# Splitting a one-hot sort on TensorE into 96 columns ahead of the first sums and 352 inside the convolution's turns

## The chip, the cores and the metric

One Trainium2 chip, one core. The metric is the device time of one launch in microseconds; runs of the kernel before gave 5640.47 to 5652.09 us, median 5641.47. Engines: PE (TensorE), DVE (VectorE), ACT (ScalarE), POOL (GpSimd) and SP (SyncE), each with an instruction queue of its own; DMAs are issued from the queues of SP, ACT and POOL.

## What is computed

A network over x (6250 nodes, 256 features) and 100,000 edges (src, dst), each layer with a residual:

```python
x = x + mlp0([layernorm(x), mean over src of edge_attr_64, u[0]])        # L0_gnn, 448 -> 512 -> 256
x = x + sum over 8 experts of softmax gate * expert(layernorm(x))         # L0_ffn, dense
x = x + tanh(batchnorm(segment_sum(edge_weight * (ln(x) @ ham)[src], dst)))  # L1_gnn, "convolution"
x = x + sum over the best 2 of 4 experts, gated by a graph attention      # L1_ffn
```

The gates of the last layer come from a graph attention over a graph of its own, with 131,072 edges (`L1_ffn_edge_index`). The sort in question belongs to that third graph.

## The kernel before, in words

**Tables.** For each graph the edges are put in the order of their target node, in chunks of 128 edges that have one tile of 128 nodes as their target. DVE and ACT work out a slot for each edge. Edges stand as columns of 128 (one edge per partition): 782 columns for graph 0, 782 for graph 1, 1024 for graph 2. POOL writes one column into the table in device memory with one indirect DMA (`scatter`, L776 to L788, records `rec0`, `rec1`, `rec2`). SP stages the columns' slots and payloads ahead of it (`stage_pairs`).

**The sort on PE.** The last `SORT` = 288 columns of graph 2 (`SORTED` = 9 turns of 2 x 16) are not scattered by POOL but sorted on PE, ahead of everything else that PE does. For a column, DVE makes two f16 one-hots: of the edge's place in its chunk (`at16`, 128 wide, L1074) and of its chunk (`where16`, 1072 wide, L1075). ACT scales the first by the two halves of the record's value (`high16`, L1612; `low16`, L1613). PE multiplies each of the two with `where16` and adds up in PSUM (L1770 and L1771, 512 + 512 + 48 columns for each value; the two values in sums of their own). A ring of `SR` = 4 buffers joins the three. DVE then takes the sums out of PSUM and joins the values (L1077 to L1087), and ACT writes the whole table (L1615). POOL's scatters of graph 2 come on top of it: 18 turns of 32 columns ahead of the convolution, and `LATE` = 5 turns behind its gathers.

**First sums (graph 0).** In three parts (`sum_records0`, `make_onehots0`), 704 chunks in the first two and 256 in the third. ACT loads the records of a part once POOL has scattered it (L1621). DVE needs the sort's table written (`s_fill[2]`) before it starts, since the buffers overlap (L1121).

**Dense layers.** `dense` turns over 13 groups of 4 tiles on PE, DVE and ACT; the normed result `xl` is stored by ACT (L1658) and read by the convolution's gather.

**Convolution (graph 1).** 52 turns of two sets of 8 chunks. POOL gathers 8 x 128 rows of `xl` for a set (L812) once PE has used the set's last rows (`s_mm1`). SP loads the records (L690). DVE makes the one-hots of both sets first (L1279; each set waits for PE's sums of that set in the turn before), then adds the sums of each set into `big` (L1288). PE has 4 matmuls for a chunk (2 instructions of f32, each in two passes), two chunks to a bank, 8 banks (L1912). An engine's instructions run in program order.

**After it.** The 5 late scatter turns on POOL, beside batch norm, tanh and projection on the others; then the attention's edges with the last experts on PE; then the sum of the experts.

Names and lines that the steps touch:

```python
with pe.Fori(0, C1) as i:                                    # L1904
    for s in range(2):
        pe.wait_ge(s_g1[s], i * (16 * SC) + 16 * SC)         # rows have landed
        pe.wait_ge(s_ad1[s], i + FREE)                       # the set's banks are free
        for c in range(SC):
            pe.wait_ge(s_oh1[s], i * SC + (c + 1))
```

Of the kernel before, what the change touches and what calls it, by code (L numbers as in the profile page):

```python
# [19 lines left out]
F32 = mybir.dt.float32  # L20
# [9 lines left out]
P = 128  # L30
# [49 lines left out]
def build(nc, t, out):  # L80
# [15 lines left out]
    TAIL = N - (TILES - 1) * P  # L96
    KD, KG, KF = D // P, GH // P, H2 // P
# [17 lines left out]
    SORTED = 9  # L115
# [11 lines left out]
    SORT = SORTED * 2 * g2.stage  # L127
    KEPT = g2.cols - SORT
    FILL = [2 * SC, 64, 16]
# [4 lines left out]
    ITERS[2] -= SORTED  # L134
# [5 lines left out]
    with ctx:  # L140
# [56 lines left out]
        scalars = rX.take(4, SORT)  # L197
        pos_f, chunk_f, high_f, low_f = (scalars[:, q, :] for q in range(4))
        iota16 = rX.take(CMAX, dt=F16)
        whole1 = rX.take(CMAX, dt=I32)  # L200
        assert rX.at <= 3 * TMAX
        rX.restart(6 * TMAX)
# [3 lines left out]
        whole2 = rX.take(CMAX, dt=I32)  # L206
        sorted2 = rX.take(CMAX, R2)

        rB = Region("rB", KD * TPAD * P)
# [26 lines left out]
        xTb, xl3 = rS.take(KD, W), rS.take(TG, D)  # L236
        rS.restart()
# [108 lines left out]
        two = lambda a, at: [(a[:, 0:1024], at[:, 0:1024]), (a[:, 1024:CMAX], at[:, 1024:CMAX])]  # L346
        MORE = CMAX - 1024
        assert 0 < MORE <= 64 and g2.chunks == CMAX
# [69 lines left out]
        s_sorted = sem("sorted_records")  # L418
        s_sum0 = sem("earlier_sums0")
# [53 lines left out]
        s_ad1 = pair("added1")  # L473
# [45 lines left out]
        for two in (s_mm, s_mm1, s_v2, s_a2, s_ad1, s_c2):  # L519
            free_again += two  # L520
# [15 lines left out]
        whole_tiles = N // P  # L536
# [68 lines left out]
        def _(sp):  # L605
# [149 lines left out]
        def _(pool):  # L755
# [5 lines left out]
            pool.sem_inc(s_mask, 2)  # L761
            pool.sem_inc(s_hc, FREE_PAIR)
# [64 lines left out]
        def _(v):  # L827
# [228 lines left out]

            d.add(v.memset(where16[:, 0, 0:512], 0.0))
            d.add(v.memset(high16[:, 0, :], 0.0))
            signal(s_szero)
            d.add(v.tensor_copy(iota16, iota_c))  # L1060
            src_ = py2.bitcast(I32)[:, KEPT:g2.cols, 0]
            d.add(v.tensor_scalar(whole1[:, 0:SORT], src_, 3, None, ALU.arith_shift_right))
            d.add(v.tensor_scalar(whole2[:, 0:SORT], src_, 7, None, ALU.bitwise_and))
            own()
            d.add(v.tensor_copy(high_f, whole1[:, 0:SORT]))
            d.add(v.scalar_tensor_tensor(out=low_f, in0=whole2[:, 0:SORT], scalar=256.0, in1=py2[:, KEPT:g2.cols, 1], op0=ALU.mult, op1=ALU.add))
            own()
            d.add(v.tensor_scalar(low_f, low_f, 1.0, None, ALU.add))
            own()
            with v.Fori(0, SORT // SR) as i:  # L1070
                for j in range(SR):
                    u = past((i, 0), SR, j)
                    v.wait_ge(s_smm, u + 1)
                    v.tensor_scalar(at16[:, j, :], iota16[:, 0:P], pos_f[:, bass.ds(u, 1)], None, ALU.is_equal).then_inc(s_soh, 1)  # L1074
                    v.tensor_scalar(where16[:, j, :], iota16, chunk_f[:, bass.ds(u, 1)], None, ALU.is_equal).then_inc(s_soh, 1)  # L1075
            v.wait_ge(s_smm, SORT + SR)
            for into, first, more in ((whole1, 0, 0), (whole2, 1024, 64)):  # L1077
                d.add(v.tensor_copy(into[:, 0:1024], psum[:, first:first + 1024]))
                d.add(v.tensor_copy(into[:, 1024:CMAX], bank[4][:, more:more + MORE]))
# [3 lines left out]
            d.add(v.tensor_scalar(lo_i, whole2, 255, None, ALU.bitwise_and))  # L1083
            d.add(v.tensor_scalar(hi_i, whole2, 8, None, ALU.arith_shift_right))
            own()
            d.add(v.tensor_scalar(sorted2[:, :, 1], lo_i, -1.0, None, ALU.add))
            d.add(v.scalar_tensor_tensor(out=sorted2.bitcast(I32)[:, :, 0], in0=whole1, scalar=8.0, in1=hi_i, op0=ALU.mult, op1=ALU.add))  # L1087
# [184 lines left out]
            with v.Fori(0, C1) as i:  # L1272
                d.enter(i, 2 * SC)
                for s in range(2):
                    v.wait_ge(s_m1[s], i * 16 + 16)
                    v.wait_ge(s_mm1[s], i * SC + FREE)
                    record = mring[:, s, :].bitcast(F32)
                    for c in range(SC):
                        v.tensor_scalar(oh[:, s * SC + c, :], iota[:], record[:, c * R1 + 1:c * R1 + 2], record[:, c * R1 + 2:c * R1 + 3], ALU.is_equal, ALU.mult).then_inc(s_oh1[s], 1)  # L1279
                for s in range(2):  # L1280
                    _, at = nc.values_load_multi_w_load_instructions(off1[:, bass.ds(i * (2 * SC) + s * SC, SC)], engines=DVE_ONLY, min_val=0, max_val=(TILES - 1) * P, skip_runtime_bounds_check_because=CLAMPED)
                    for c in range(SC):
                        if c % 2 == 0:
                            v.wait_ge(s_mm1[s], i * SC + (c + 2) + FREE)
# [5 lines left out]
            d.leave(C1)  # L1290
# [253 lines left out]
        def _(a):  # L1544
# [63 lines left out]
            with a.Fori(0, SORT // SR) as i:  # L1608
                for j in range(SR):
                    u = past((i, 0), SR, j)  # L1610
                    a.wait_ge(s_soh, i * (2 * SR) + (2 * j + 1))
                    a.activation(high16[:, j, :], at16[:, j, :], ACT.Identity, scale=high_f[:, bass.ds(u, 1)]).then_inc(s_sval, 1)  # L1612
                    a.activation(low16[:, j, :], at16[:, j, :], ACT.Identity, scale=low_f[:, bass.ds(u, 1)]).then_inc(s_sval, 1)  # L1613
# [47 lines left out]
            store_tokens((None, GROUPS))  # L1661

# [79 lines left out]
        def _(pe):  # L1742
# [15 lines left out]

            pe.wait_ge(s_szero, 1)
            for b in range(5):  # L1760
                mm = pe.matmul(bank[b], high16[:, 0, :], where16[:, 0, 0:512], start=True, stop=False, skip_group_check=True)
            mm.then_inc(s_smm, SR)
            with pe.Fori(0, SORT // SR) as i:
                for j in range(SR):
                    pe.wait_ge(s_soh, i * (2 * SR) + (2 * j + 2))
                    pe.wait_ge(s_sval, i * (2 * SR) + (2 * j + 2))
                    pe.sem_inc(s_ppass, 1)
                    for value, first, more in ((high16, 0, 0), (low16, 2, 64)):
                        for b in range(2):
                            pe.matmul(bank[first + b], value[:, j, :], where16[:, j, b * 512:(b + 1) * 512], start=False, stop=False, skip_group_check=True)  # L1770
                        mm = pe.matmul(bank[4][:, more:more + MORE], value[:, j, :], where16[:, j, 1024:CMAX], start=False, stop=False, skip_group_check=True)  # L1771
                    mm.then_inc(s_smm, 1)
# [131 lines left out]
            with pe.Fori(0, C1) as i:  # L1904
                for s in range(2):
                    pe.wait_ge(s_g1[s], i * (16 * SC) + 16 * SC)
                    pe.wait_ge(s_ad1[s], i + FREE)
                    for c in range(SC):
                        pe.wait_ge(s_oh1[s], i * SC + (c + 1))
                        for k in range(KD):  # L1910
                            at = (c % 2) * KD * P + k * P
                            mm = pe.matmul(bank[4 * s + c // 2][:, at:at + P], rows1[:, s * SC + c, k * P:(k + 1) * P], oh[:, s * SC + c, :], start=True, stop=True)  # L1912
                        mm.then_inc(s_mm1[s], 1)

            for s in range(2):
                pe.wait_ge(s_ad1[s], C1 + FREE)
# [135 lines left out]
```

## Time and profile before

| what | value |
|---|---|
| median of 3 runs | 5641.47 us |
| the profiled execution | 5646.51 us, span 5644.7 us |
| granted TensorE clock, mean of the span | 0.855 of full speed |
| POOL busy | 4063.0 us (72%), 4217 instructions |
| PE busy | 3930.6 us (70%), 21307 instructions |
| DVE / ACT busy | 3041.6 us (54%) / 1622.7 us (29%) |
| POOL, lines 788, 812, 823 | 2300 scatters, 832 and 1072 gathers |

In a row of a timeline the columns are the start in us, the time in us, the engine, the line, the operation, output <- input, the shapes, the count, and in brackets the idle time before it and what ended it. Rows that start close together are merged ("x32"). SPq and ACTq are the queues' own instructions, such as the issue of a DMA. A granted clock of 1.00 is 2.4 GHz, 0.50 is 1.2 GHz.

### The profile page before, as it was taken

Reading aid. Unit: us, or ns where it says so; the run is one execution under the profiler, and the core shown is the slowest. Engines: PE = TensorE matmul, PEld = TensorE weight load, DVE = VectorE, ACT = ScalarE, POOL = GpSimd, SP = SyncE. Lnnn points to the kernel's source line nnn. Section 1 sums busy time; section 2 is a strip of 40 time slices with the busy share of each in tenths; the row PEclk is TensorE's granted clock in tenths of the full one; section 3 lists DMA queues with packets and bytes.
Section 4 is the critical chain, followed back from the end, with each engine's and each line's share of the span. In section 5 each row is a group of like instructions: output and inputs, shape, how many; then the busy total and the mean of one; then the engine's idle time right before and its main releaser. Section 6 shows DMA issues by size and latency. Waiting matters only on the chain.

```text
span 5644.7 us, 84209 instructions
## 1 busy us (share of the span) xinstructions
PE 3930.6 (70%) x21307; PEld 2665.6 (47%) x21308; DVE 3041.6 (54%) x8376; ACT 1622.7 (29%) x2692; POOL 4063.0 (72%) x4217
## 2 busy tenths in 40 slices
PE   0000297557999999999955556555778888888870
PEld 0000044444555555555545555554555565555550
DVE  7789877994323323333245555554654444444448
ACT  4886475001222222222200000000334434434330
POOL 2777777777777777777777777777777777777770
PEclk9999998557999999999977776777778888988885
DMA  7232423731000000000023333335011111111126
GB/s 286 52 54 55 117 49 73 195 99 22 7 7 6 10 6 6 6 6 10 6 72 104 104 104 104 104 104 123 3 20 30 30 31 30 28 32 28 32 50 217
DMA packets 502229, 341.86 MB, mean 61 GB/s; under 512 B 374584, under 2 KB 422094, under 8 KB 500078
## 3 DMA queue, kind: packets, MB, share of 16 engines
q0 software_dynamic: 147840, 148.68, 12.3%
q1 hardware_dynamic: 304856, 112.83, 8.0%
q10 hardware_dynamic: 49430, 79.37, 4.4%
q14 instruction: 86, 0.70, 0.0%
q8 instruction: 17, 0.28, 0.0%
HBM read 231.84 MB, written 107.91 MB: 60 GB/s over the span
## 4 chain that ended last, share of the span: by engine, by line
PE 37%; POOL 19%; issue 18%; DVE 14%; DMA 7%; ACT 3%; DVEq 1%; ACTq 1%; POOLq 0%; SPq 0%
PE psum L1829 14%; POOL rD L823 10%; PE psum L1843 9%; POOL rH L812 7%; PE psum L1912 4%; PE psum L1770 4%; DMA rH<-xl,mring 3%; POOL rec L788 3%; DVE rO L1138 2%; DMA rD<-gat,mring 2%; PE psum L1979 2%; DVE rX L970 1%; ACT rB L1556 1%; DVE rS L1137 1%; DVE rX L1532 1%
## 5 line engine op out<-in xcount | busy, mean ns | idle before, releaser
L788 POOL DMA_INDIRECT rec<-pring,iring x1518 | 1460.7, 962 | 469.6 <-issue 469.6
L823 POOL DMA_INDIRECT rD<-gat,mring x1072 | 1018.9, 950 | 347.5 <-issue 338.2
L788 POOL DMA_INDIRECT rec<-rD,iring x782 | 779.8, 997 | 340.4 <-issue 232.8
L812 POOL DMA_INDIRECT rH<-xl,mring x832 | 800.9, 963 | 282.6 <-issue 255.7
L1912 PE MATMUL psum<-rO,rH 128*128 128x128 f32 x3328 | 615.5, 370 | 487.6 <-DMA rH<-xl,mring 430.3
L1912 PEld LDWEIGHTS psum<-rO,rH 128*128 128x128 f32 x3328 | 595.9, 282 | 507.4 <-DMA rH<-xl,mring 224.4
L1288 DVE TENSOR_TENSOR rB<-rB,psum 128x256 f32 x832 | 350.4, 421 | 479.2 <-PE psum L1912 407.4
L1196 DVE SCALAR_TENSOR_TENSOR rX<-psum,gate,rX 128x256 f32 (+1 forms) x416 | 181.1, 479 | 789.0 <-PE psum L1843 784.2
L1634 ACT ACTIVATE rH<-psum,bnf 128x512 f32<-128x512 f32 x416 | 323.7, 778 | 884.9 <-PE psum L1829 884.9
L1979 PE MATMUL psum<-rB,rS 128*128 x832 | 482.4, 721 | 4.4 <-issue 4.4
L1987 PE MATMUL psum<-rS,rH 128*128 128x256 f32 x1664 | 421.5, 411 | 3.0 <-DVE ham L1398 3.0
L1829 PE MATMUL psum<-rH,rB 128*128 128x512 f32 x832 | 408.7, 637 | 0.9 <-ACT rH L1634 0.9
L1843 PE MATMUL psum<-rB,rH 128*128 128x256 f32 x1664 | 376.2, 379 | 0.9 <-ACT rH L1634 0.9
L1829 PE MATMUL psum<-rS,rB 128*128 128x512 f32 x832 | 375.7, 594 | 1.4 <-DVE rS L1250 1.4
L1987 PEld LDWEIGHTS psum<-rS,rH 128*128 128x128 f32 x1664 | 335.1, 206 | 61.0 <-issue 6.2
L1843 PEld LDWEIGHTS psum<-rB,rH 128*128 128x128 f32 x1664 | 316.1, 190 | 88.6 <-issue 49.0
L963 DVE TENSOR_TENSOR_SCAN psum<-rX,rE,psum 128x136 f32<-128x136 f32 (+4 forms) x250 | 319.1, 1291 | 46.4 <-ACT rX L1571 37.6
L1668 ACT ACTIVATE rB<-psum 128x512 f32 (+1 forms) x26 | 14.1, 594 | 1140.5 <-PE psum L1922 1140.5
L1746 PE MATMUL psum<-ones,rE 128*50 128x1 f32 x10 | 1.6, 232 | 449.5 <-DVEq L837 449.5
L1416 DVE TENSOR_REDUCE rD<-psum 128x64 f32<-128x192 f32 x134 | 47.8, 357 | 414.0 <-DMA rD<-gat,mring 259.2
L1770 PE MATMUL psum<-rX 128*128 128x512 f16 x1152 | 264.7, 378 | 8.4 <-ACT rX L1613 8.4
L2015 PE MATMUL psum<-rD,rO 128*128 128x20 bf16 x3216 | 139.4, 176 | 172.8 <-DVEq L837 172.6
(300 smaller groups left out, 6663.3 us busy)
## 6 DMA issues: line engine op xcount, KB each, us to landing
rec<-rB SPq DMA_DIRECT2D x60, 528.0 KB, 15.0
rS<-rec ACTq DMA_DIRECT2D x120, 264.0 KB
rB<-experts_out SPq DMA_DIRECT2D x13, 2048.0 KB, 10.7
rD<-in_edge_attr SPq DMA_DIRECT2D x45, 544.0 KB
rec<-pring,iring POOLq DMA_INDIRECT x1518
rD<-gat,mring POOLq DMA_INDIRECT x1072
rH<-xl,mring POOLq DMA_INDIRECT x832
experts_out<-ham ACTq DMA_DIRECT2D x52, 256.0 KB, 2.1
```

The lines of the kernel that those rows point to most:

```text
L788: pool.indirect_dma_start(into, bass.IndirectOffsetOnAxis(ap=iring[:, s, c:c + 1], axis=0), record, None).then_inc(s_sc[s], 16)
L812: pool.indirect_dma_start(rows1[:, s * SC + c, :], None, xl_d[:], bass.IndirectOffsetOnAxis(ap=mring[:, s, c * R1:c * R1 + 1], axis=0)).th ...
L823: pool.indirect_dma_start(r2[:, s, c * GW:(c + 1) * GW], None, gat_d[:], bass.IndirectOffsetOnAxis(ap=mring[:, s, c * R2:c * R2 + 1], axis ...
L963: v.tensor_tensor_scan(cums[j % 3][:, 0:T], masks[j][:, a:z], zeros[:, 0:T], start, ALU.add, ALU.add).then_inc(s_scan, 1)
L1288: d.add(v.tensor_tensor(a, a, sums_, ALU.add))
L1634: a.activation(into, bank[4 + hidden % 2], func, bias=bias, scale=scale).then_inc(s_hr, 1)
L1770: pe.matmul(bank[first + b], value[:, j, :], where16[:, j, b * 512:(b + 1) * 512], start=False, stop=False, skip_group_check=True)
L1829: mm = pe.matmul(bank[4 + hidden % 2], w_, x_, start=(n == 0), stop=(n == len(products) - 1))
L1843: mm = pe.matmul(bank[6 + b][:, j * D:(j + 1) * D], x_, w_, start=(n == 0), stop=(n == len(ps) - 1))
L1912: mm = pe.matmul(bank[4 * s + c // 2][:, at:at + P], rows1[:, s * SC + c, k * P:(k + 1) * P], oh[:, s * SC + c, :], start=True, stop=True)
L1979: mm = pe.matmul(bank[3 + u % 2], FW1[:, e, k, m * P:(m + 1) * P], big[:, k, bass.ds(past(g, W, 0), W)], start=(k == 0), stop=(k == KD - 1))
L1987: mm = pe.matmul(bank[5][:, j * D:(j + 1) * D], HB[:, (e % 2) * KF + k, (2 * m + j) * P:(2 * m + j + 1) * P], FW2[:, e, k, :], start=(k == ...
```

## The change

POOL's share of graph 2 goes from 23 to 18 turns: 96 columns are sorted ahead of the first sums, 352 inside the first 44 turns of the convolution (8 a turn), 576 are scattered (13 turns ahead of the convolution, 5 behind it). Both values of a record now go into one sum (the high one scaled by 64 and the one-hot by 32, the low one by 1/32). The chunk sums of the convolution use banks 4 to 7 in place of all 8, freed pair by pair (`s_pair`); the sort has banks 0 to 2. ACT stores the columns' scalars in device memory, and SP loads them back ahead of the convolution, and the scattered table behind 13 turns of scatters. After turn 44 DVE takes the sums out, adds them to that table, and ACT writes it again; POOL's late scatters and SP's load of the last experts' weights wait for that write. The core of the diff:

```diff
-    SORTED = 9
+    SORTED, SORTED_LATER = 3, 11
-    SORT = SORTED * 2 * g2.stage
+    SORT_A, SORT_C = SORTED * 2 * g2.stage, SORTED_LATER * 2 * g2.stage
+    SORT = SORT_A + SORT_C
+    PER_TURN = 8
+    SORT_TURNS = SORT_C // PER_TURN
-    ITERS[2] -= SORTED
+    ITERS[2] -= SORTED + SORTED_LATER
...
+            sp.wait_ge(s_xst, 16 * (GROUPS + 1))
+            sp.dma_start(sort_scalars_c, sort_d[:]).then_inc(s_ssb, 16)
+            for s in range(2):
+                sp.wait_ge(s_sc[s], before2 + 16 * k * (ITERS[2] - LATE))
+            sp.dma_start(flat(table2).bitcast(I32), r2v).then_inc(s_tab, 16)
             with sp.Fori(0, C1 - 1) as i:
...
+            sp.wait_ge(s_fill[2], 32)
             sp.dma_start(FW1, t["L1_ffn_W1"].rearrange("e (k p) n -> p e k n", p=P)).then_inc(s_w4, 16)
...
+            pool.wait_ge(s_fill[2], 32)
             for it in range(ITERS[2] - LATE, ITERS[2]):
...
+            def place_onehots(at_, where_, iota_, pos_, chunk_, j, u, turn):
+                v.wait_ge(s_smm, turn)
+                v.tensor_scalar(at_[:, j, :], iota_[:, 0:P], pos_[:, u], None, ALU.is_equal).then_inc(s_soh, 1)
+                v.tensor_scalar(where_[:, j, :], iota_, chunk_[:, u], 32.0, ALU.is_equal, ALU.mult).then_inc(s_soh, 1)
...
             d.add(v.memset(big, 0.0))
+            v.wait_ge(s_xst, 16 * (GROUPS + 1))
...
+            v.wait_ge(s_ssb, 16)
+            def convolution(i, sorting):
                 for s in range(2):
...
                 for s in range(2):
+                    if sorting:
+                        for j in range(s * (PER_TURN // 2), (s + 1) * (PER_TURN // 2)):
+                            u = past(i, PER_TURN, j)
+                            place_onehots(at16c, where16c, iota16c, pos_c, chunk_c, j % SR, bass.ds(u, 1), u + (SORT_A + SR + 1))
...
-                        sums_ = bank[4 * s + c // 2][:, (c % 2) * KD * P:(c % 2 + 1) * KD * P].rearrange("p (k n) -> p k n", k=KD)
+                        sums_ = bank[4 + p_ % 4][:, (c % 2) * KD * P:(c % 2 + 1) * KD * P].rearrange("p (k n) -> p k n", k=KD)
                         d.add(v.tensor_tensor(a, a, sums_, ALU.add))
-                    signal(s_ad1[s])
+                        if c % 2:
+                            signal(s_pair)
+            with v.Fori(0, SORT_TURNS) as i:
...
+                convolution((i, 0), True)
...
+            v.wait_ge(s_smm, SORT + 2 * SR)
+            v.wait_ge(s_tab, 16)
+            for c in range(0, CMAX, 512):
+                z = min(c + 512, CMAX)
+                d.add(v.tensor_copy(whole_c[:, c:z], psum[:, c:z]))
...
+            d.add(v.tensor_scalar(lo_i, whole_c, 255, None, ALU.bitwise_and))
+            d.add(v.tensor_scalar(hi_i, whole_c, 8, None, ALU.arith_shift_right))
...
+            d.add(v.tensor_tensor(table2[:, :, 1], lo_i, table2[:, :, 1], ALU.add))
+            d.add(v.tensor_tensor(from_, from_, hi_i, ALU.add))
+            signal(s_merged)
+            with v.Fori(0, C1 - SORT_TURNS) as i:
...
+            a.dma_start(sort_d[:], sort_scalars).then_inc(s_ssd, 16)
...
+            with a.Fori(0, SORT_TURNS) as i:
+                for j in range(PER_TURN):
+                    place_values(high16c, low16c, at16c, high_c, low_c, j % SR, bass.ds(i * PER_TURN + j, 1), i * (2 * PER_TURN) + (2 * SORT_A + 2 * j + 1))
+            a.wait_ge(s_merged, 1)
+            a.dma_start(r2v, flat(table2).bitcast(I32)).then_inc(s_fill[2], 16)
...
+            def place_column(high_, low_, where_, j, turn):
+                pe.wait_ge(s_soh, turn)
+                pe.wait_ge(s_sval, turn)
+                pe.sem_inc(s_ppass, 1)
+                for value in (high_, low_):
+                    for c in range(0, CMAX, 512):
+                        z = min(c + 512, CMAX)
+                        mm = pe.matmul(psum[:, c:z], value[:, j, :], where_[:, j, c:z], start=False, stop=False, skip_group_check=True)
+                mm.then_inc(s_smm, 1)
...
+            def convolution(i, sorting):
                 for s in range(2):
...
+                        if c % 2 == 0:
+                            pe.wait_ge(s_pair, past(i, SC, p_ + 1))
...
+                        if sorting and (c + 1) % (2 * SC // PER_TURN) == 0:
+                            j = s * (PER_TURN // 2) + c // (2 * SC // PER_TURN)
+                            place_column(high16c, low16c, where16c, j % SR, past(i, 2 * PER_TURN, 2 * SORT_A + 2 * j + 2))
```

## Rows read from the trace of the kernel before

**Rows 1.** The span in 40 slices: busy tenths of POOL, then the granted clock in tenths.

```profile
POOL 2777777777777777777777777777777777777770
...
PEclk9999998557999999999977776777778888988885
```

**Rows 2.** Line 788: shortest/median/longest call in ns, first and last start in us.

```profile
L788 POOL DMA_INDIRECT rec<-rD,iring x782: 954/958/1728, 104.5 to 1125.2; - x196
...
L788 POOL DMA_INDIRECT rec<-pring,iring x1518: 954/958/1534, 1126.5 to 4139.0; - x190
```

**Rows 3.** Timeline, DVE takes the sorted sums out and starts the first sums.

```profile
942.75 1.22 DVE L1078 CAST rX<-psum 128x1024 int32<-128x1024 f32 x1 [2.89 <-PE psum L1771]
...
945.37 0.72 DVE L1083 TENSOR_SCALAR rX<-rX 128x1072 int32<-128x1072 int32 x1
...
947.38 1.27 DVE L1087 SCALAR_TENSOR_TENSOR rX<-rX 128x1072 int32<-128x1072 int32 x1
...
967.40 0.63 DVE L1137 TENSOR_TENSOR rS<-rS 128x512 f32<-128x512 f32 x1
```

**Rows 4.** The chain of waits, in order of time: start us, us, what.

```profile
1089.84 8.27 DMA rS<-rec
...
1207.91 8.93 PE psum L1787 x14
...
1310.94 14.24 PE psum L1829 x24
...
1456.23 3.45 PE psum L1843 x16
```

**Rows 5.** Timeline, end of the dense layers and first sums of the convolution.

```profile
2851.39 0.95 POOL L788 DMA_INDIRECT rec<-pring,iring  x1 [0.30 <-issue]
...
2858.65 0.39 ACTq L1658 DMA_DIRECT2D xl<-rS  x1
...
2884.38 6.14 PE L1912 MATMUL psum<-rO,rH 128*128 128x128 f32 x32 [32.64 <-DMA rH<-xl,mring]
```

**Rows 6.** Line 812, the convolution's gather.

```profile
L812 POOL DMA_INDIRECT rH<-xl,mring x832: 940/946/10906, 2862.7 to 3934.8; - x167
```

**Rows 7.** Line 823, the gather behind it.

```profile
L823 POOL DMA_INDIRECT rD<-gat,mring x1072: 938/944/1072, 4143.7 to 5505.4; - x179
```

**Rows 8.** Timeline, columns of the sort in steady state.

```profile
850.25 0.59 PE L1770 MATMUL psum<-rX 128*128 128x512 f16 x2
...
850.55 0.25 DVE L1074 TENSOR_SCALAR rX<-rX 128x128 f16<-128x128 f16 x1 [0.25 <-PE psum L1771]
...
850.71 0.59 PE L1770 MATMUL psum<-rX 128*128 128x512 f16 x2
...
850.94 0.40 ACT L1612 ACTIVATE rX<-rX 128x128 f16<-128x128 f16 x1 [0.22 <-DVE rX L1074]
...
851.25 0.38 ACT L1613 ACTIVATE rX<-rX 128x128 f16<-128x128 f16 x1
```

**Rows 9.** Line 788 in two stretches: window, length, busy (calls), clock, DMA share, GB/s.

```profile
400.00:500.00 100.00, 75.92 (x80) 1.00 0.29 55
...
700.00:800.00 100.00, 77.75 (x74) 1.00 0.25 48
```

**Rows 10.** Timeline, one turn of the convolution.

```profile
3116.88 5.47 PE L1912 MATMUL psum<-rO,rH 128*128 128x128 f32 x32 [4.09 <-DMA rH<-xl,mring]
...
3121.66 2.08 DVE L1288 TENSOR_TENSOR rB<-rB,psum 128x256 f32 x4 [0.73 <-PE psum L1912]
...
3124.43 4.32 DVE L1279 TENSOR_SCALAR rO<-iota,mring 128x128 f32<-128x128 f32 x16 [0.69 <-DVE rB L1288]
```

**Rows 11.** PE in stretches of the convolution, columns as above.

```profile
2872.00:3936.00 1064.00, 606.73 (x3284) 0.74 0.38 105
...
3108.90:3109.90 1.00, 1.00 (x6) 0.50 0.37 111
...
3112.90:3113.90 1.00, 0.00 (x0) 1.00 0.46 131
```

More of the change, by code:

```diff
@@ L196, in build @@
         rX.restart()
-        scalars = rX.take(4, SORT)
-        pos_f, chunk_f, high_f, low_f = (scalars[:, q, :] for q in range(4))
+        scalars = rX.take(SORT, 4)
+        pos_f, chunk_f, high_f, low_f = (scalars[:, :, q] for q in range(4))
         iota16 = rX.take(CMAX, dt=F16)
-        whole1 = rX.take(CMAX, dt=I32)
+        SCALARS = rX.at - 4 * SORT_A
         assert rX.at <= 3 * TMAX
+        sort_scalars = rX.ap[:, 4 * SORT_A:rX.at]
         rX.restart(6 * TMAX)
@@ L205, in build @@
         at16, high16, low16 = (rX.take(SR, P, dt=F16) for _ in range(3))
[L206 removed]
+        whole1, whole2 = rX.take(CMAX, dt=I32), where16.rearrange("p a b -> p (a b)").bitcast(I32)[:, 0:SORT]
         sorted2 = rX.take(CMAX, R2)
+        assert rX.at <= whole_tiles * D and SORT <= 2 * CMAX
+        sort_d = nc.dram_tensor("sort_scalars", [P, SCALARS], F32)
         rB = Region("rB", KD * TPAD * P)
@@ L236, in build @@
         xTb, xl3 = rS.take(KD, W), rS.take(TG, D)
+        rS.restart()
+        sort_scalars_c = rS.take(SCALARS)
+        scalars_c = sort_scalars_c[:, 0:4 * SORT_C].rearrange("p (a b) -> p a b", b=4)
+        pos_c, chunk_c, high_c, low_c = (scalars_c[:, :, q] for q in range(4))
+        iota16c = sort_scalars_c[:, 4 * SORT_C:SCALARS].bitcast(F16)
+        where16c = rS.take(SR, CMAX, dt=F16)
+        at16c, high16c, low16c = (rS.take(SR, P, dt=F16) for _ in range(3))
+        whole_c = rS.take(CMAX, dt=I32)
+        table2 = rS.take(CMAX, R2)
         rS.restart()
@@ L345, in build @@
         cums = [psum[:, 1024 * q:1024 * q + TMAX] for q in range(3)]
-        two = lambda a, at: [(a[:, 0:1024], at[:, 0:1024]), (a[:, 1024:CMAX], at[:, 1024:CMAX])]
-        MORE = CMAX - 1024
-        assert 0 < MORE <= 64 and g2.chunks == CMAX
+        assert 1024 < CMAX <= 1536 and g2.chunks == CMAX
         assert TILES <= 7 * PB0 and TILES < 2 * PB
@@ L518, in build @@
         free_again = [s_nhr, s_nb, s_nt, s_hr, s_yr, s_fhr, s_fyr] + s_yst
-        for two in (s_mm, s_mm1, s_v2, s_a2, s_ad1, s_c2):
+        for two in (s_mm, s_mm1, s_v2, s_a2, s_c2):
             free_again += two
@@ L1054, in _ @@
             own()
+            d.add(v.tensor_copy(iota16, iota_c))
+            src_ = py2.bitcast(I32)[:, KEPT:g2.cols, 0]
+            d.add(v.tensor_scalar(whole1[:, 0:SORT], src_, 3, None, ALU.arith_shift_right))
+            d.add(v.tensor_scalar(whole2, src_, 7, None, ALU.bitwise_and))
+            own()
+            d.add(v.tensor_scalar(high_f, whole1[:, 0:SORT], 64.0, None, ALU.mult))
+            d.add(v.scalar_tensor_tensor(out=low_f, in0=whole2, scalar=256.0, in1=py2[:, KEPT:g2.cols, 1], op0=ALU.mult, op1=ALU.add))
+            own()
+            d.add(v.tensor_scalar(low_f, low_f, 1.0, 1.0 / 32, ALU.add, ALU.mult))
             d.add(v.memset(where16[:, 0, 0:512], 0.0))
@@ L1059, in _ @@
             signal(s_szero)
[L1060 to L1070, printed above, removed]
+            v.sem_inc(s_ssc, 1)
+            def place_onehots(at_, where_, iota_, pos_, chunk_, j, u, turn):
+                v.wait_ge(s_smm, turn)
+                v.tensor_scalar(at_[:, j, :], iota_[:, 0:P], pos_[:, u], None, ALU.is_equal).then_inc(s_soh, 1)
+                v.tensor_scalar(where_[:, j, :], iota_, chunk_[:, u], 32.0, ALU.is_equal, ALU.mult).then_inc(s_soh, 1)
+            with v.Fori(0, SORT_A // SR) as i:
                 for j in range(SR):
                     u = past((i, 0), SR, j)
[L1073 to L1079, printed above, removed]
+                    place_onehots(at16, where16, iota16, pos_f, chunk_f, j, bass.ds(u, 1), u + 1)
+            v.wait_ge(s_smm, SORT_A + SR)
+            v.wait_ge(s_ssd, 16)
+            for c in range(0, CMAX, 512):
+                z = min(c + 512, CMAX)
+                d.add(v.tensor_copy(whole1[:, c:z], psum[:, c:z]))
             own()
@@ L1757, in _, with clear_sorted @@
                 mm.then_inc(s_brow, 1)
+            def clear_sorted(high_, where_):
+                for c in range(0, CMAX, 512):
+                    z = min(c + 512, CMAX)
+                    mm = pe.matmul(psum[:, c:z], high_[:, 0, :], where_[:, 0, 0:z - c], start=True, stop=False, skip_group_check=True)
+                return mm
+            def place_column(high_, low_, where_, j, turn):
[3 more added lines that the diff above has]
+                for value in (high_, low_):
+                    for c in range(0, CMAX, 512):
+                        z = min(c + 512, CMAX)
+                        mm = pe.matmul(psum[:, c:z], value[:, j, :], where_[:, j, c:z], start=False, stop=False, skip_group_check=True)
+                mm.then_inc(s_smm, 1)
             pe.wait_ge(s_szero, 1)
[L1760 to L1763, printed above, removed]
+            clear_sorted(high16, where16).then_inc(s_smm, SR)
+            with pe.Fori(0, SORT_A // SR) as i:
                 for j in range(SR):
[L1765 to L1772, printed above, removed]
+                    place_column(high16, low16, where16, j, i * (2 * SR) + (2 * j + 2))
             pe.wait_ge(s_w, 16 * weight_loads)
```

72 lines of the change are left out of this document (48 added, 24 removed).

## The prediction

> **What bounds the kernel now.** I read the page's slices first [rows 1]. The reader is to see that POOL is seven tenths busy in all slices but the first and the last, and that the granted clock stands at nine tenths or more up to slice 20 of 40 (2822 us), but for the first sums, and at about seven tenths in the convolution behind it. A busy share does not say who ends a stage, so the second view is the start and end of POOL's lines. The 782 scatters of graph 0 begin at 104.5 and the graph 1 and 2 scatters begin at 1126.5 [rows 2], with no pause between them. The third is DVE and PE around the sort: DVE takes the sorted sums out from 942.75 on, and starts the first sums at 967.40 [rows 3]. The chain of waits then shows one path to the dense layers: loads of records, DVE's sums up to 1207.91, the clearing of the banks for the last third (8.93 us), the last third, and the first dense matmul at 1310.94 [rows 4]. The dense layers are PE's own path. They end with the store at 2858.65, and POOL's last scatter before the gather starts at 2851.39, so the two queues arrive within 8 us of each other [rows 5]. In the convolution POOL sets the pace: 832 gathers from 2862.7 to 3934.8, one of them 10.9 us long [rows 6]. Less those 10 extra us that is 1063 us, or 20.45 us in each of 52 turns, of which 16 gathers at 0.95 + 0.30 of issue [rows 5, 6], 20.0 us, are POOL's own. After it the late scatters end at 4139.0 and the next gathers begin at 4143.7 [rows 2, 7]; the change leaves that part as it is.
>
> **The front.** The sort ahead of the sums goes from 288 to 96 columns. PE passes one value of a column in 0.46 us (850.25 to 850.71), so one column in 0.92 us [rows 8]; 192 fewer are 177 us. The first sums then start at about 790. They can't end 177 us sooner: the last third of them needs all 782 scatters, and these end at 1125 for any length of sort. POOL passes 74 calls in 100 us beside the sort and 80 without it [rows 9], so 177 us without a sort give it about 10 us: 1115. Behind that come the landing (2), a load of 264 KB that took 8.27 in the chain, with its issue 10, and the last third. This took from 1207.91 + 8.93 to 1310.94, 94 us [rows 4], to which I add 5, since before two of its sets were made during the clearing, which now lies in the wait. That is 1226 for the first dense matmul, 85 us earlier. Bounds: 70 (POOL no faster, the loads slower) and 90. The extra preparation and the store of the scalars (1 MB) lie beside the 88 us that the short sort still takes; a longer store would hold up only the first sums, which end in a wait for POOL anyway.
>
> **POOL's 160 fewer scatters.** I credit them with nothing. They would end near 2640 instead of 2852, but the gather waits for the dense layers, whose store comes at about 2774. Without the reduction POOL would now be the late one by some 78 us, so it protects the 85 us and adds none. SP's new loads (scalars 1 MB, table 1.1 MB) stand on its queue ahead of the records of turn 1. Those records are needed about 20 us later, because the first sums come at 2884.38 and the gather starts at 2862.7 [rows 5, 6]; if that cover is too short it costs some us once. The merged table is written by ACT after turn 44. POOL's late scatters and SP's expert weights wait for it, behind 8 turns (164 us) of cover.
>
> **A sort turn.** 44 of the 52 turns now also take 8 columns: on DVE two one-hots each, on ACT two scalings each, on PE six matmuls each. By sums of work nothing overflows: PE has 8 x 0.92 = 7.4 for the columns and two sets at 3.45 for the chunks (16 matmuls of 256 columns took 3.45 us at full clock [rows 4]; a set's 32 of 128 have as many), in all 14.3 of 20.45 us. What counts is the order. In each turn DVE makes all 16 one-hots of the records first, and those of the second set wait for PE's second set of the turn before. Only then come columns 0 to 3. PE, in order, wants column 0 after the first two chunks. So from the end of PE's last pair:
> - DVE's last additions and the loop, until the next one-hots: PE's set ends at 3116.88 + 5.47 = 3122.35, the one-hots start at 3124.43 [rows 10]: 2.1 us.
> - 16 one-hots: 4.3 us [rows 10].
> - column 0: DVE's one-hot at 850.55, ACT's second scaling done at 851.25 + 0.38 [rows 8]: 1.1 us.
> - PE then runs 7 columns (6.4) and 7 pairs of chunks at 0.86 (6.0): 12.4 us.
> - column 4 waits for DVE's additions of the pair ahead of it: 1.0 for two (four took 2.08 [rows 10]), 0.2 until DVE sees the sums, and 1.1 for the column, against 1.8 of PE's own work: 0.5 us.
>
> That closes a loop of 20.4 us at full clock, no longer than POOL's turn of 20.45 by itself. The last pair of set 0 is summed some 8 us before the loop closes, so POOL's next rows (10 + 2 us) land about 4 us after it, in time for the pair that precedes column 0. Four banks in place of eight hold nobody up either: a pair needs the bank of four pairs earlier, and DVE has emptied it some 5 us before. The wider one-hot's extra multiplication is covered by ACT's two scalings, which end later.
>
> **The clock.** In that loop PE stands still for about 5 of the first 7.5 us. In the convolution of before PE stands for some 4 us ahead of each set, and part of the set then runs at 1.2 GHz: the granted clock is 1.00 in the gap at 3112.9 and 0.50 at 3108.9, inside the set before it [rows 11]. A set takes 606.73 / 104 = 5.8 us of PE on the mean, against 3.45 at 2.4 GHz. So one gap costs PE 2.4 us. Before, this lay in POOL's shade. In the new loop it lies on the path. Bounds are no cost (20.45 us a turn, POOL again) and two such gaps (25.2). I take one and a part for the second, short halt, 3.3 in all: 23.7 us. The extra is 23.7 - 20.45 = 3.25 us, times 44 = **143 us**. POOL's small stalls of before are inside the slack.
>
> **The merge** stands between turns 44 and 45 on DVE, with the one-hots of turn 45 queued behind it and PE behind those: copies of 1072 columns out of PSUM (1.22 for 1024), two integer operations at 0.72, two sums at 1.27 [rows 3], and PE's last column ahead of it: 6 us, between 0 (POOL fills a set meanwhile) and 8.
>
> **Sum.** -85 + 143 + 6 = +64 us. On the profiled execution (5646.5 us, span 5644.7) that gives 5710; its time lies 5 us over the median of the runs, 5641.5, so I forecast **5705**.
>
> **A rule against it.** POOL's calls beside the sort of before still came at 74 for 80 [rows 9], and at this loss, 0.6 us a turn, POOL's turn becomes 21.1 and stays below 23.7. The Trainium skill (SBUF - State Buffer, Who interferes with whom) says that VectorE in a two-port mode shuts GpSimd out of their shared ports for the whole instruction; the trace shows a loss of 8%, not of the one-hots' whole time.
>
> **Rivals.**
> - *PE keeps its clock* (faster). The columns fill the gaps, and the profile's sort ran at 1.00 throughout [rows 9]; against it, there PE never waited, and here it waits 5 us in one piece. The turn is then 20.45 to 21, at most 0.55 over: 44 x 0.55 = 24, so -85 + 24 + 6 = -55: 5587. It decides from a turn below 22.2 us (79 / 44 = 1.8 us over 20.45).
> - *The gap is only half paid*: DVE gets to column 0 sooner, or PE's low clock falls on the pair that waits anyway. Turn 21.9: -85 + 64 + 6 = -15: 5626.
> - *DVE's one-hots shut POOL out entirely.* At most 0.92 us a column, 7.4 a turn, 27.8 us: -85 + 326 + 6 = +247: 5888. The pace of POOL beside the sort [rows 9] speaks against it. (It is the rule of the Trainium skill named above.)
> - *Two full gaps a turn* (25.2): -85 + 209 + 6 = +130: 5771. This is the upper end of the forecast's own mechanism.
>
> **Chances.** A measurement of this kernel can tell about 0.2%, 11 us, from no change. The forecast (a turn of 22.9 to 24.6, 5660 to 5755) gets 0.70; two gaps 0.03; PE keeps its clock 0.11; half paid 0.13, of which about half lies within 11 us; POOL shut out 0.03. That is faster 0.19, same 0.06, slower 0.75. The range 5615 to 5755 holds the forecast and the half-paid gap and leaves out the others, under 2 in 10; the forecast's own range is 5660 to 5755.
>
> **What would show it.** The first dense matmul near 1226 and POOL idle for over 100 us ahead of the gather; 44 turns of about 23.7 us and then turns near 20; PE's largest waits in the convolution on ACT (column 0), no longer on the rows; a granted clock there still well under 1; DVE's merge once, about 6 us; from the late scatters on a plain shift. I am wrong if the turns with columns stay under 22.2 us, or if the first dense matmul moves by much less than 70 us or more than 90.

## The result and the profile after

The changed kernel takes **5689.77 us** (median of 4 runs, 5688.59 to 5694.11) against 5640.97 for the kernel before in the same comparison (4 runs): +48.8 us, ratio 1.0083, 95% interval 1.0066 to 1.0101. It is slower, on the side and inside the range that were forecast (5705; 5615 to 5755).

The profiled execution took 5688.99 us, with a span of 5687.3 and a mean granted clock of 0.869. Its page, first the busy times and then two rows of the slices (POOL's busy tenths, PE's granted clock):

```profile
span 5687.3 us, 88327 instructions
PE 4010.1 (71%) x22268; PEld 2627.3 (46%) x22269; DVE 3111.5 (55%) x8703; ACT 1712.2 (30%) x3012; POOL 3901.0 (69%) x4057
...
POOL 2777777777777777774366666667777777777770
PEclk9999975569999999999888888887778888988875
```

Against [rows 1], POOL now has a dip to 4 and 3 tenths in the nineteenth and twentieth slice (it has run out of scatters), and 6 instead of 7 tenths in the convolution. In the convolution POOL no longer sets the pace alone. The lines of POOL's scatters between 2600 and 2800 us, of the gather, and of the first dense matmuls, by their first and last starts:

```profile
L814 POOL DMA_INDIRECT rec<-pring,iring x29: 954/958/964, 2599.2 to 2636.0; - x29
...
L838 POOL DMA_INDIRECT rH<-xl,mring x832: 940/946/1634, 2760.3 to 3976.9; - x167
...
L1918 PE MATMUL psum<-rD,rG x208: 592/592/1193, 1219.5 to 2586.4; 128*128 128x512 f32 x104
```

These starts and the same of before split the difference of the spans, +42.6 us, without a rest:
- up to the first dense matmul: 1219.5 instead of 1310.94 [rows 4]: -91.4;
- from there to the first gather call: 1540.8 instead of 1551.8: -11.0;
- from the first gather call to the last: 1216.6 instead of 1072.1 [rows 6]: +144.5;
- behind it: 1710.4 instead of 1709.9: +0.5.

**The front.** The chain of waits around the end of graph 0's scatters (start, duration, what):

```profile
1114.36 0.96 POOL rec L814
1115.63 2.19 DMA rec<-rD,iring
1118.17 2.82 DMA rS<-rec
1121.83 1.23 DVE rO L1170
...
1205.67 3.92 DVE rS L1189 x7
...
1219.52 13.98 PE psum L1918 x24
```

POOL's last call, the landing, the load of records, DVE's sums of the last third, the dense layers: this is the order that the prediction gave, with POOL at its start.

**A turn of the convolution.** From the start of one turn's first one-hot to the next it takes 23.85 us (median of turns 4 to 43, from the starts of L1317). PE's, DVE's and ACT's timeline around the start of one turn:

```profile
3362.31 0.97 DVE L1331 TENSOR_TENSOR rB<-rB,psum 128x256 f32 x2 [0.92 <-PE psum L2007]
3363.99 4.19 DVE L1317 TENSOR_SCALAR rO<-iota,mring 128x128 f32<-128x128 f32 x16 [0.70 <-DVE rB L1331]
3366.20 1.13 PE L2007 MATMUL psum<-rO,rH 128*128 128x128 f32 x8 [3.12 <-DVE rO L1317]
3368.09 0.26 DVE L1101 TENSOR_SCALAR rS<-rS 128x128 f16<-128x128 f16 x1
3368.80 0.39 ACT L1680 ACTIVATE rS<-rS 128x128 f16<-128x128 f16 x1
3369.29 1.95 PE L1854 MATMUL psum<-rS 128*128 128x512 f16 x6 [1.96 <-ACT rS L1680]
3371.06 2.05 PE L2007 MATMUL psum<-rO,rH 128*128 128x128 f32 x8
3372.91 1.70 PE L1854 MATMUL psum<-rS 128*128 128x512 f16 x6
3374.45 1.14 PE L2007 MATMUL psum<-rO,rH 128*128 128x128 f32 x8
```

PE stands 3.1 us ahead of the first pair and, one pair later, 2.0 us for column 0. The view puts the first halt down to DVE's one-hots (L1317). But the first matmul needs only the first of them, and that was done at 3364.33 (0.34 us behind 3363.99). What came last were POOL's rows: the eighth and last gather call of the set started at 3363.21,

```profile
3363.21 0.94 POOL L838 DMA_INDIRECT rH<-xl,mring  x1 [0.30 <-issue]
```

its rows had landed at 3365.93, by the semaphore that the matmul waits for, and the pair started at 3366.20. In all of turns 4 to 43 the pair starts 0.2 to 0.3 us behind the rows' landing and at least 1.7 us behind the first one-hot. So the first halt is for the rows. It is the second that closes the loop: column 0 was ready only at 3369.2, 1.9 us behind the end of that pair.

Behind the halts the first column takes 1.95 instead of 1.07 us and the next pair 2.05 instead of 1.14: that is PE at the lower of its two clocks (granted 1.00 up to 3366.2, 0.50 from 3367.4 to 3373.0, 1.00 again from 3374.5). PE's waits from 2850 to 3780 us (line waited for, us in all, times, longest) and POOL's:

```profile
PE psum L2007 <- DVE rO L1317: 92.6, 30, 3.2
PE psum L1854 <- ACT rS L1680: 61.8, 33, 2.1
PE psum L2007 <- DMA rH<-xl,mring: 40.2, 9, 5.2
PE psum L1854 <- DVE rS L1102: 32.3, 39, 0.8
```

```profile
POOL rH L838 <- issue: 179.0, 549, 2.3
POOL rH L838 <- PE psum L2007: 142.5, 72, 3.7
```

PE waits for POOL's rows at the start of a turn (the first and third lines), then for ACT and DVE at the columns, and POOL waits for PE. New against the kernel before are the waits at the columns and POOL's for PE, which were 11.3 us in all there (from 2862 to 3936 us).

### The profile page after: what moved, and what is told of

It is laid out like the page before. It is cut to its first block, busy times and chain, and to the rows that moved or that the text cites. A ratio compares the mean times of both kernels' runs of the same rounds, so it can differ in the third digit from the quotient of the medians.

```text
span 5687.3 us, 88327 instructions
## 1 busy us (share of the span) xinstructions
PE 4010.1 (71%) x22268; PEld 2627.3 (46%) x22269; DVE 3111.5 (55%) x8703; ACT 1712.2 (30%) x3012; POOL 3901.0 (69%) x4057
## 4 chain that ended last, share of the span: by engine, by line
PE 37%; POOL 23%; issue 15%; DVE 12%; DMA 8%; SPq 2%; DVEq 1%; ACT 1%; POOLq 0%; ACTq 0%
PE psum L1918 14%; POOL rec L814 12%; POOL rD L850 10%; PE psum L1932 8%; PE psum L2007 6%; PE psum L1854 5%; DMA rD<-rA 3%; DMA rD<-gat,mring 2%; DVE rO L1317 2%; DMA rec<-rD,iring 2%; POOL rH L838 1%; PE psum L2081 1%; DVE rB L1331 1%; SPq L634 1%; DVE rX L1600 1%
## 5 line engine op out<-in xcount | busy, mean ns | idle before, releaser
L814 POOL DMA_INDIRECT rec<-pring,iring x1358 | 1304.4, 961 | 419.7 <-issue 419.7
L814 POOL DMA_INDIRECT rec<-rD,iring x782 | 766.7, 980 | 343.9 <-issue 238.6
L2007 PE MATMUL psum<-rO,rH 128*128 128x128 f32 x3328 | 541.0, 317 | 232.9 <-DVE rO L1317 121.8
L2007 PEld LDWEIGHTS psum<-rO,rH 128*128 128x128 f32 x3328 | 475.5, 222 | 291.6 <-issue 221.0
L1854 PE MATMUL psum<-rS 128*128 128x512 f16 (+1 forms) x2112 | 438.1, 348 | 108.1 <-ACT rS L1680 71.7
L1679 ACT ACTIVATE rS<-rS 128x128 f16<-128x128 f16 x352 | 138.5, 393 | 844.0 <-DVE rS L1101 844.0
L1854 PEld LDWEIGHTS psum<-rS 128*128 128x128 f16 x2112 | 192.4, 106 | 289.5 <-issue 186.5
L1887 PE MATMUL psum<-rS,rO 128*128 128x66 bf16 x960 | 162.9, 241 | 210.3 <-DVE rO L1173 207.8
```

The costliest lines, as they stand in the source:

```text
L814: pool.indirect_dma_start(into, bass.IndirectOffsetOnAxis(ap=iring[:, s, c:c + 1], axis=0), record, None).then_inc(s_sc[s], 16)
L1854: mm = pe.matmul(psum[:, c:z], value[:, j, :], where_[:, j, c:z], start=False, stop=False, skip_group_check=True)
L2007: mm = pe.matmul(bank[4 + p_ % 4][:, at:at + P], rows1[:, s * SC + c, k * P:(k + 1) * P], oh[:, s * SC + c, :], start=True, stop=True)
```

## The experiments

The theory: a loop from DVE's one-hots over column 0 to PE's set closes at 23.85 us, some of it lost to PE's clock. The rivals: the clock costs nothing on it; DVE's columns shut POOL out; four PSUM banks in place of eight hold PE up. Each edit is against the changed kernel. "Turn" is worked out from the starts of every sixteenth gather call, as the median and mean of turns 4 to 43 (every seventh or so has an extra POOL gap of 2 us, in the kernel before too, so the mean mostly lies above the median); "clock" is the granted clock from 2850 to 3700 us. Ratios are to the kernel before, with their 95% interval.

| run | turn, us | clock | time, us | ratio |
|---|---|---|---|---|
| changed kernel | 23.85 / 23.81 | 0.86 | 5689.8 | 1.0083 (1.0066 to 1.0101) |
| e1 filler in both halts | 21.5 / 21.9 | 0.99 | 5607.5 | 0.9936 (0.9919 to 0.9952) |
| e2 split one-hots | 21.0 / 21.6 | 0.90 | 5597.3 | 0.9919 (0.9902 to 0.9935) |
| e3 no later columns | 20.1 / 20.4 | 0.73 | 5549.2 | 0.9834 (0.9814 to 0.9854) |
| e4 PE places none | 20.4 / 20.6 | 0.75 | 5552.3 | 0.9840 (0.9820 to 0.9859) |
| e5 e1 and e2 | 20.7 / 21.1 | 1.00 | 5572.6 | 0.9878 (0.9861 to 0.9895) |
| e7 filler ahead of a turn | 23.2 / 22.6 | 0.95 | 5639.6 | 0.9991 (0.9980 to 1.0001) |
| e8 filler at column 0 | 22.3 / 22.7 | 0.91 | 5645.1 | 1.0007 (0.9997 to 1.0017) |
| e9 e2 and e7 | 20.7 / 21.1 | 0.98 | 5579.3 | 0.9894 (0.9876 to 0.9912) |
| e10 as e9, 18 matmuls | 20.8 / 21.0 | 1.00 | 5574.0 | 0.9888 (0.9869 to 0.9906) |
| e11 columns last on PE | 20.6 / 20.7 | 0.92 | 5551.5 | 0.9842 (0.9829 to 0.9856) |
| e12 e11 and e2 | 20.05 / 20.4 | 0.93 | 5538.5 | 0.9825 (0.9810 to 0.9840) |

The kernel before has a turn of 20.1 / 20.4.

**e1: the clock.**

```diff
+    for _ in range(times):      # 12 ahead of a sort turn, 6 ahead of column 0
+        pe.matmul(bank[3], iota16c[:, 0:P], iota16c[:, 0:512], start=True, stop=True)
```

> Edit: TensorE gets 12 throw-away matmuls of 512 columns (16-bit operands, into a PSUM bank that nothing reads) ahead of each sort turn, and 6 more ahead of column 0; they lie in the two halts that the profile of the changed kernel shows there (2.2 us from DVE's first one-hot to PE's first pair, 2.0 us at column 0), at 0.21 us each by that profile's sort matmuls at full clock: 2.6 and 1.3 us. My theory (the loop DVE's one-hots, column 0, PE's set closes at 23.85 us, and about 2.5 us of that is PE at its lower clock behind the halts): PE keeps its clock, the turn becomes 21.0 to 21.7, the kernel 5690 - 44 x (2.2 to 2.8) = 5567 to 5593, and the granted clock of the turns rises from 0.85 to over 0.95. Rival (the loop is long by its work, the clock costs nothing on it): the turn stays at 23.8 and the time at 5690, or more where a filler is late. Rival (DVE shuts POOL out): no change either.

The turn is in the expected band at 21.5. The time is 14 us over it, since nearly every seventh turn still took 24.1 to 24.3 and the gather started 4 us later. The stretch from 2850 to 3700 us, of the changed kernel and then of this run (busy us and counts of PE, PEld, DVE, ACT, POOL; granted clock; DMA):

```profile
2850.00:3700.00 850.00, 643.29 (x4015) 450.74 (x4014) 551.02 (x1709) 179.55 (x568) 555.78 (x571) 0.86 0.31 89
```

```profile
2850.00:3700.00 850.00, 768.95 (x5044) 502.06 (x5043) 603.40 (x1870) 197.33 (x624) 603.85 (x623) 0.99 0.34 97
```

PE is given more work, its clock goes from 0.86 to 0.99, and 623 gathers fit where 571 did. The rival by which the clock costs nothing falls: 2.35 us of a turn are the clock (1.9 by the means).

**e2: the order on DVE.**

```diff
-    for s in range(2): one-hots of set s
-    columns 0 to 3
+    one-hots of set 0
+    columns 0 to 3
+    one-hots of set 1
```

> Edit: in the sort turns DVE makes the 8 one-hots of the second set of records after columns 0 to 3 instead of before them; nothing else. My theory: 2.1 us of one-hots (half of 4.2) leave the path to column 0, so the turn falls to 21.7 at most, and to 20.5 if the shorter halt also keeps PE's clock: 5690 - 44 x (2.1 to 3.3) = 5545 to 5598. Rival (DVE's work as a sum, or its lock on POOL, sets the pace): the turn stays at 23.8, 5690. Rival (four PSUM banks in place of eight): stays at 23.8, or gets longer, since DVE's additions come later.

21.0, inside the expected band, at a clock of 0.90. Moving half of the one-hots off the path to column 0 gives 2.8 us (2.2 by the means), against the 2.1 of their own time. DVE does the same work and POOL is not slower for it, so both rivals named there fall. PE's waits at the columns are nearly gone (8.4 us from 2850 to 3700, against 85.7 in the changed kernel). The halt for the rows of the first set stays, 3.1 us in most turns.

**e3: no later columns.** The edit drops the columns' work in the turns on DVE, ACT and PE.

> The kernel leaves out the 352 later columns: DVE, ACT and PE do nothing for them in the turns, so 352 x 128 records are missing from the table of the second graph; loads, merge, store, the four banks and the front stay. My theory: a turn is POOL's own again, 20.0 to 20.2, so 5690 - 44 x 3.7 - 2 = 5520 to 5530, and the front alone is worth 100 us against the kernel before (5641 - 100 - 11 of a shorter gather start, + merge). Rival (four banks hold PE up): turns over 20.5, a time over 5545.

The turn is POOL's again, with the four banks, so the rival of the banks falls by its turn (over 20.5). The time missed my band by 19 us and is over that rival's 5545 too: I had priced a turn at 3.7 us over POOL's where the means give 3.4, and the part behind the gather took 1718 us here against 1710. Against the kernel before, this run is 93 us faster: its gather starts 101 us earlier, and 8 us are lost behind it.

**e4: DVE and ACT, but not PE.** The edit drops PE's matmuls and waits for the columns; a free buffer is told by ACT.

> The kernel leaves out PE's part of the later columns: DVE makes their one-hots and ACT scales them as in the changed kernel, with a free buffer told by ACT instead of PE, and PE neither waits for them nor multiplies them (352 x 128 records are missing from the table). My theory: DVE has some 20 us of work in a turn but nobody's order hangs on it, so the turn is 20.0 to 21.0: 5520 to 5570. Rival (DVE's columns shut POOL out of their shared ports): POOL's own pace becomes slower, a call with its issue at 1.4 us or more instead of 1.25, the turn 22.5 to 24: 5630 to 5690.

20.4: DVE's columns cost POOL's turn 0.1 us on the mean and 0.3 at the median. Shutting POOL out falls as the cause. What is long is the path through PE.

**e5: both mends.**

> Edit: the two edits together (one-hots of the second set behind columns 0 to 3, and the 12 + 6 throw-away matmuls). My theory: the loop at full clock, 21.5 us in the filler's run, loses the 2.1 us of one-hots and falls to 19.4, below POOL's own turn, which was 20.0 to 20.2 without any columns (22 in every seventh): conv stage 1070 to 1090 us from the first gather to the last, time 5550 to 5570. Rival (DVE's sum of work sets the pace of the run with split one-hots, 20.9 us): the turn stays at 20.8 to 21, 5585 to 5600.

It beats both kernels, yet the turn of 20.7 is not POOL's 20.1, the stage took 1098 us, over the expected 1070 to 1090, and the time is 3 us over its band; the rival's band was not met either. With the clock at 1.00, something else was left.

**e6: 8 instead of 11 in the constant.** This tests what POOL's fewer scatters are worth.

```diff
-    SORTED, SORTED_LATER = 3, 11
+    SORTED, SORTED_LATER = 3, 8
```

> Edit: 8 instead of 11 in the constant for the later columns: 256 columns in 32 turns, and 96 scatters more for POOL ahead of the gather. In the changed kernel's profile POOL's last scatter ahead of the gather starts at 2636.0 and the gather at 2760.2, so 96 x 1.25 = 120 us end at about 2757. My theory (a turn with columns costs 23.85 against 20.4 with none, and POOL's fewer scatters are worth nothing while it idles there): the gather still starts at 2760 to 2768, 12 turns give back 3.4 each, 41 us: 5645 to 5655. Rival (POOL's relief is worth something): the gather starts later by up to 120 us, 5690 or more.

POOL's last scatter started at 2755.1, and the gather still started at 2761.2. The median was 5659.28 (ratio 1.0034, 1.0021 to 1.0046), 4 us over the band, with runs from 5651 to 5665; its gather stage took 1174.2 us in the profiled execution, the fastest of the six, 42.4 less than in the changed kernel, for 41 expected. While POOL idles, its relief is worth nothing. A turn with columns costs 3.5 us by that stage; by the medians of the times, 30.5 us for 12 turns, it is 2.5.

**e7 and e8: one filler each.**

> Edit: of the filler only the 12 matmuls ahead of the first pair of a turn (2.6 us), none at column 0. With both fillers the turn was 21.5 instead of 23.85. If the halt ahead of the pair is what lowers the clock: 21.5 to 22, 5605 to 5625. If the halt at column 0 (2 us) is enough by itself: 23 to 23.9, 5670 to 5690.

> Edit: of the filler only the 6 matmuls at column 0 (1.3 us), none ahead of the first pair. If the halt at column 0 is what lowers the clock: 21.5 to 22, 5605 to 5625. If the halt ahead of the pair (2.2 us) is enough by itself: 23 to 23.9, 5670 to 5690. Runs in which each filler gives half would say that the two halts act together.

Neither time is in a band; of the turns, e7's 23.2 alone lies in one. By the means, each filler gives 1.1 to 1.2 us of the 1.9 that both give, by the times 50 and 45 of 82 us. That is near the third outcome that e8's text names, but it does not show that the halts act together, since two separate costs would add up in the same way. In e7 the loss is there or not, turn by turn: 12 of 40 turns took 21.5, as with both fillers, and most of the others 23.0 to 23.4. (e8's profile is of its longest run, 9 us over the median.)

**e9 and e10: the filler moved.**

> Edit: the split one-hots with the 12 throw-away matmuls ahead of a turn only, none at column 0. In the run with both edits the turn was 20.7 where POOL's own is 20.1; its timeline shows the 6 matmuls at column 0 (1.46 us) when column 0 has long been ready, and POOL waiting 0.6 us a turn for PE's set behind them. If these 1.46 us are what is left: turn 20.1 to 20.3, 5550 to 5560. If the clock falls again without them (the halt of 1.7 us for rows is then open to it): 20.7 to 21.1, 5570 to 5595.

> Edit: as the one before, with 18 matmuls ahead of the turn (3.9 us) in place of 12 (2.7 us): they reach to within 0.5 us of the rows' landing. If the halt behind the filler costs clock: faster than with 12, 20.1 to 20.3 a turn, 5550 to 5560. If it doesn't: as with 12, or up to 0.5 us a turn longer, where the filler is late for the rows.

e9 fell into the band for a clock that falls again (0.98), but e10 holds the clock at 1.00 without a matmul at column 0 and stays at 20.8. So the 1.46 us at column 0 were not what was left, and that theory fell. In e10 both engines still wait for each other:

```profile
PE psum L2023 <- DMA rH<-xl,mring: 48.1, 45, 2.3
...
POOL rH L838 <- PE psum L2023: 21.5, 28, 1.6
```

A set keeps its buffer of rows until its last pair, and with three columns between its pairs that takes 7.1 us on PE (a set's first pair starts at 3350.32 in this run, its last ends at 3357.43); only then may POOL's calls for the next turn begin. This led to the last two kernels.

**e11: the columns behind the pairs, on PE alone.**

```diff
-        if sorting and (c + 1) % (2 * SC // PER_TURN) == 0:
-            place_column(...)     # one behind each pair of chunks
+    if sorting:
+        for j in range(s * (PER_TURN // 2), (s + 1) * (PER_TURN // 2)):
+            place_column(...)     # four behind the four pairs
```

> Edit: on PE alone, the four columns of a set stand behind its four pairs of chunks instead of one behind each pair; DVE, ACT, POOL and SP as in the changed kernel, no filler. What the runs so far leave: with PE's clock held (1.00) and the one-hots split, a turn was still 20.7 to 20.8 and not 20.1, and POOL waited some 0.5 us a turn for PE's set, which takes 7 us with the columns inside it. My theory (PE meets column 0 too early in its order, and the columns inside a set hold its rows' buffer from POOL): column 0 is wanted 2.6 us later, when DVE and ACT have it, and a set's rows are free after its pairs, so the turn is POOL's own, 20.1 to 20.4, the time 5550 to 5565, with a granted clock that may well stay under 0.95. Rival (the one-hots' order on DVE is needed too): 21 to 22.5, 5590 to 5650. Rival (PE's columns and DVE's work are too much for a turn as a sum): 20.7 to 21, 5575 to 5590.

5551.5 us: 138 us less than the changed kernel and 87 less than the kernel before, by moving one block of code on one engine. PE's timeline of this run:

```profile
3353.63 5.14 PE L2007 MATMUL psum<-rO,rH 128*128 128x128 f32 x32 [4.73 <-DMA rH<-xl,mring]
3358.61 3.81 PE L1854 MATMUL psum<-rS 128*128 128x512 f16 x24
3363.49 3.84 PE L2007 MATMUL psum<-rO,rH 128*128 128x128 f32 x32 [1.07 <-DMA rH<-xl,mring]
```

No column waits at all. From 2850 to 3700 us PE waits 176.2 us for rows, in 74 halts; three more, 9.0 us, the view puts down to the one-hots. A set of 32 matmuls still takes 5.14 us behind a halt of 4.73 and 3.84 behind one of 1.07: the clock still falls, but in POOL's shade. The median turn of 20.6 lies 0.2 over the band. The edit does two things at once, it wants column 0 later and frees the rows earlier; their shares were not separated.

**e12: with the split one-hots too.**

> Edit: PE's columns behind the pairs of their set, and DVE's split one-hots too. My theory: POOL sets the pace already without the split, so it adds nothing: 20.1 to 20.4, within 6 us of the run without it. Rival (the split is needed): faster than that run by 20 us or more.

It is 13 us faster than e11, between the two bands; I had expected nothing. Of the spans' 18 us, 5 lie ahead of the gather and 13 in it. Both runs' waits are alike; POOL's own calls differ (calls, busy us, mean ns of one, idle), in e11 and then in e12:

```profile
L838 POOL DMA_INDIRECT rH<-xl,mring x656 | 636.8, 971 | 214.1 <-issue 198.0 <-PE psum L2007 9.9 <-DMA mring<-rec 6.1
```

```profile
L838 POOL DMA_INDIRECT rH<-xl,mring x665 | 633.3, 952 | 217.2 <-issue 197.0 <-DMA mring<-rec 11.0 <-PE psum L2015 9.2
```

19 ns for each of 704 calls are the 13 us. Why a call is longer beside one order of DVE's work than beside the other is not settled.

## Why the prediction was right, and where it was not

- **Front, -85.** The path was as given: POOL's last scatter of graph 0 began at 1115.6 (1115 forecast), and the last third followed. The gain was 91.4, outside the bound of 90, which the prediction itself names as a sign of being wrong. The term mis-sized is the load of records: I took the 8.27 us of [rows 4], and it took 2.82. That POOL's end came out to a microsecond is in part luck: 74 calls for 80 over 177 us are 13 us at 1.25 a call, not the 10 of the sum.
- **Dense layers, no change.** They took 11.0 us less. The prediction has no term for that; see the last section.
- **POOL's 160 fewer scatters, 0.** They ended at 2637 (2640 forecast), 123 us ahead of the gather, and e6 gave 96 of them back with the gather's start 0.9 us later.
- **Sort turn, 23.7.** It was 23.85 at the median. That it came so near is luck: two of its terms missed by about 1 us in opposite directions. The one-hots (4.2 for 4.3), column 0's way (1.1) and DVE's end of a turn (1.8 for 2.1) held. The clock cost 2.35 instead of 3.3. With the clock held (e1) the turn was 21.5 instead of 20.4. From column 0's start to the end of the last pair PE took 14.4 us there (3349.28 to 3363.67), where the sum has 12.4 and 0.5. A pair and a column pass in 1.9 us (in the changed kernel pairs start at 3352.48 and 3354.38), not in 1.78, which is 0.8 over seven of each. The halts among them take 1.0 instead of 0.5, since PE also waits for the rows of the second set (0.42 us), which the sum does not have. The end of the last pair is the rest. The held terms gave 0.4 back. So the step "no longer than POOL's turn" failed: the loop was over POOL's turn even without the clock.
- **The cover for POOL's rows.** The rows landed 3.75 us behind PE's last pair (3362.18 to 3365.93), where the prediction has about 4. "In time for the pair that precedes column 0" held in so far as that pair ended before column 0 was ready. With column 0 earlier (e2) the halt for these rows is what is left ahead of the columns, and with the clock held (e1, e5, e10) PE waited for the rows of the second set too.
- **Times 44, +143.** The stage grew by 144.5: 43 turns at 3.4 over before are 146.6, the first turn lost 5.4 (30.0 before, with the long call of [rows 6], 24.6 after), and the merge's turn added 2.1; 1 us is left over.
- **Merge, 6.** The turn behind it took 22.2 instead of 20.1: 2.1, inside 0 to 8.
- **PE's largest waits on column 0, no longer on the rows.** This failed. The largest is still for the rows, one step earlier: the halts ahead of the pairs are 132.8 us from 2850 to 3780 (92.6 of them under the name of the one-hots), against 61.8 on ACT for column 0. They cost the turn clock; by themselves they do not lengthen it in most turns, as column 0 comes later still.
- **The rule weighed.** POOL's call was 973 ns in the changed kernel against 954 with no later columns (e3): 0.3 us a turn, where I allowed 0.6. By the Trainium skill (SBUF - State Buffer, Who interferes with whom) DVE in a two-port mode that takes the shared ports first holds POOL out for the whole instruction; the 7.4 us a turn that this gave do not show in any run. Whether DVE was in such a mode here, no run shows.
- **The rivals.** "PE keeps its clock" was priced at 5587 with a turn of 20.45 to 21; held by the filler, it gave 21.5 and 5607, faster than before as that rival said.
- **The chances.** As listed they add up to 0.76 for slower and 0.18 for faster, not 0.75 and 0.19.

What the sum never asked is where PE has its columns. It took their place between the pairs as given and priced the waits that followed; e11 shows that this place was nearly the whole loss: the columns cost 140.6 us against e3, and moving them gave 138.3 back.

## What to carry to other kernels

When work is put into the gaps of an engine that runs in order, its total is the smaller question; ask of each added wait what stands behind it and who gets a buffer back only then. Put the added work behind the hand-over (here the pairs that free POOL's rows), not between its parts. A lost clock is worth a filler only as long as it lies on the path: a better order made it free.

## What the runs showed of the hardware that was not expected

Two halts of 2 to 3 us in a turn cost TensorE 2.35 us of lower clock. Throw-away matmuls in both won it back (granted clock 0.86 to 0.99), and in one of them about half on the mean.

The dense layers run the same matmuls in all these kernels, yet from the first of them to the gather they took 1551.8 us before, 1540.8 after, and 1539.9 to 1550.0 in e1 to e8. The stretches of dense matmuls, before and after:

```profile
1310.90:2846.00 1535.10, 1509.94 (x4858) 875.54 (x4859) 480.23 (x1565) 376.33 (x505) 1161.03 (x1210) 0.97 0.05 7
```

```profile
1219.50:2743.70 1524.20, 1498.57 (x4858) 870.55 (x4859) 480.53 (x1565) 376.09 (x505) 1072.37 (x1119) 0.98 0.05 7
```

PE is busy 11.4 us less for as many matmuls, at 0.98 instead of 0.97. It comes in steps of about 0.42 us, a matmul of 512 columns at 0.85 instead of 0.43, at a handful of places, and at a few of them the other way. One place is behind the gate's small matmuls of 8 columns, after which eight matmuls of 512 take 6.76 us in one turn of before and 5.40 in the same turn of after (granted clock 0.54 from 1446.0 to 1452.8 before, 0.69 from 1355.7 to 1361.2 after):

```profile
1446.04 6.76 PE L1829 MATMUL psum<-rH,rB 128*128 128x512 f32 x8
```

```profile
1355.78 5.40 PE L1918 MATMUL psum<-rH,rB 128*128 128x512 f32 x8
```

What decides between the two was not tried; 11 us of a result near the noise can come from it.
